# Routing of a mixture of experts moved from VectorE to GpSimd beside the first group of work

## The edit

The scores of token 0 come from plain float32 matmuls on a kept copy `h0` of token 0, in place of a trip of the logits through DRAM. The choice, the plan, the slots and the table for all 64 rows are computed by GpSimd; ScalarE copies what it needs out of PSUM. Four ways to share out the groups of four (`CUTS`) are tried in place of 16, and a rounding trick replaces the comparison with a row of steps. In the first group VectorE forms all the rests (before, GpSimd formed every second weight rest and all activation rests). The routing of the first 16 rows, and the loads of the first group's `h`, stand one quad earlier. The row sums stand at unit 11 of the first group (before: 10), the weights of the tokens at unit 14 (before: 13).

```diff
-CUTS = (FOURS + 1) ** 2
+CUTS = ((0, 4, 8), (4, 4, 4), (4, 8, 0), (8, 0, 4))
+ROUND = 12582912.0
...
@@ sync
-                if q == EARLY_Q + 9:
+                if q == EARLY_Q + 8:
                     sp.wait_ge(early_routed, 2)
...
                     load_h(0)
+                if q == EARLY_Q + 9:
                     e = sp.value_load(table[0:1, NSLOT:NSLOT + 1], min_val=0, max_val=E - 1)
                     for u in range(RING):
                         load_w(e, u)
@@ gpsimd
+            def choose_all():
+                pool.wait_ge(s_gl, 32)
+                pool.wait_ge(ratio_done, 1)
+                link(pool.tensor_scalar(add, gate_last[:, :], ratio, None, ALU.mult))
+                link(pool.tensor_tensor(add, add, gate_bias[:, :], ALU.add))
+                pool.wait_ge(noted, 1)
+                link(pool.tensor_tensor(score, found, add, ALU.add))
...
+            def plan_groups():
+                pool.wait_ge(noted, 2)
...
+                link(pool.tensor_scalar(rest, rest, 1.0 / SLOTS, (SLOTS - 1) / 2.0 / SLOTS, ALU.mult, ALU.add))
+                link(pool.tensor_scalar(rest, rest, ROUND, ROUND, ALU.add, ALU.max))
+                link(pool.tensor_scalar(plan[:, 0:E, :], rest, ROUND, None, ALU.subtract))
...
+            def plan_slots():
...
+                for e in range(E):
+                    last = pool.tensor_scalar(hot[e], slot_no[:, :], slot[:, e:e + 1], None, ALU.is_equal)
+                link(last)
+                for e in range(E):
+                    last = pool.tensor_tensor(rows[e], hot[e], rel[:, :], ALU.mult)
+                last.then_inc(row_in, 1)
+            def keep_rows():
+                pool.wait_ge(noted, 3)
+                link(pool.tensor_tensor(row_of, row_of, spare[0:1, SLOTS:NSLOT], ALU.add))
+                pool.tensor_copy(table[0:1, SLOTS:NSLOT], row_of).then_inc(routed, 1)
...
                 if first:
-                    for u in range(11):
-                        if u + 3 in POOL_UNITS:
-                            split_w(u + 3)
-                        if 1 <= u <= KC:
-                            split_act(u - 1)
-                    pool.wait_ge(routed, 3)
+                    choose_all()
+                    plan_groups()
+                    plan_slots()
+                    keep_rows()
+                    split_next(1)
+                    split_next(3)
+                    pool.wait_ge(coefs_done, 1)
...
+            def keep_h0(q):
+                pool.wait_ge(ht_done, CONV_GROUPS * (q + 1))
+                pool.tensor_copy(h0[:, :, 4 * q:4 * q + 4], ht[:, q % 2].rearrange("p (b k) c -> p k b c", b=4)[:, :, :, 0]).then_inc(h0_done, 1)
@@ scalar
-                    if first and u == 2:
-                        load_logits(B)
+                    if first and u == 2:
+                        act.wait_ge(fold_mm, 2)
+                        act.activation(found, bank[3][0:B, 0:E], ACT.Copy).then_inc(noted, 1)
+                    if first and u == 3:
+                        load_logits()
+                    if first and u == 5:
+                        act.wait_ge(pick_mm, 2)
+                        act.activation(tot, bank[5][:, 0:E], ACT.Copy)
+                        act.activation(place, bank[5][0:B, 8:8 + E], ACT.Copy).then_inc(noted, 1)
+                    if first and u == 11:
+                        act.wait_ge(row_mm, 2)
+                        act.activation(row_of, bank[5][0:1, 256 + SLOTS:256 + NSLOT], ACT.Copy).then_inc(noted, 1)
@@ vector
-            B2_STEPS, B2_STEPS_0 = {8: (0,), 9: (1,), 10: (2,)}, {14: (0,), 15: (1, 2)}
+            B2_STEPS, B2_STEPS_0 = {8: (0,), 9: (1,), 10: (2,)}, {15: (0, 1, 2)}
-                    if not (last and u + 3 >= UNITS or first and u + 3 in POOL_UNITS):
+                    if not (last and u + 3 >= UNITS):
                         split_w(g * UNITS + u + 3, (u + 3) % 4)
-                    if 0 <= m < KC and not first:
+                    if 0 <= m < KC:
                         dve.wait_ge(act_hi_done, g * KC + m + 1)
                         dve.tensor_tensor(act_lo[:, m, 0:n], ...)
-                    if first and u == 4:
-                        choose_all()
-                    if first and u == 6:
-                        plan_groups()
-                    if first and u == 7:
-                        plan_slots()
-                    if first and u == 8:
-                        below_top()
-                    if first and u == 10:
-                        keep_rows()
-                        weigh()
+                    if first and u == 2:
+                        dve.wait_ge(fold_mm, 2)
+                        gauge(bank[4], B).then_inc(ratio_done, 1)
+                    if first and u == 9:
+                        below_top()
+                    if first and u == 10:
+                        weigh()
@@ tensor
+            def scores(to, n):
+                pe.wait_ge(h0_done, n // 4)
+                for k in range(KC):
+                    pe.matmul(to, h0[:, k, 0:n], gate_raw[:, k, :], start=(k == 0), stop=(k == KC - 1))
...
                     if first and u == 2:
...
+                        scores(bank[3][0:B, 0:E], B)
                         sums(bank[4], B)
-                    if first and u == 6:
+                    if first and u == 5:
                         pe.wait_ge(pick_in, 2)
+                        pe.wait_ge(logits_done, QUADS)
                         count(REST, B)
-                    if first and u == 10:
+                    if first and u == 11:
                         pe.wait_ge(row_in, 2)
+                        pe.wait_ge(noted, 2)
...
```

More of the change, by code:

```diff
@@ L53, in fits @@
 def fits():
-    cuts = [(i, j, FOURS - i - j) for i in range(FOURS + 1) for j in range(FOURS + 1 - i)]
-    large = lambda n, f: max(0, -(-(n - FEW * f) // SLOTS))
-    return all(any(large(a - SLOTS, cut[0]) + large(b, cut[1]) + large(2 * B - a - b, cut[2]) <= SIXES - 1 for cut in cuts)
+    large = lambda n, few: max(0, -(-(n - few) // SLOTS))
+    enough = lambda *n: any(sum(map(large, n, cut)) <= SIXES - 1 for cut in CUTS)
+    return all(enough(a - SLOTS, b, 2 * B - a - b) and enough(b, a - SLOTS, 2 * B - a - b) and enough(b, 2 * B - a - b, a - SLOTS)
                for a in range(-(-2 * EARLY // E), B + 1) for b in range(B - a, B + 1))
@@ L105, in build @@
         group_no = sb("group_no", [P, GROUPS - 1])
-        steps = sb("steps", [P, MOST])
-        plan = sb("plan", [P, 2 * E, CUTS])
-        rank = sb("rank", [P, CUTS])
+        plan = sb("plan", [P, 2 * E, len(CUTS)])
+        rank = sb("rank", [P, len(CUTS)])
+        h0 = sb("h0", [P, KC, B])
         coefs = sb("coefs", [P, NSLOT // 2])
@@ L140, in build @@
         hg_hi, hg_lo = (hg_hi_even, hg_hi_odd[:, :, :]), (hg_lo_even, hg_lo_odd[:, :, :])
+        HOT, ROW, SEL, REST = 1296, 2060, 860, 872
+        r = lambda a, n, rows=B: route[0:rows, a:a + n]
+        lge, exe = [r(64 * e, C) for e in range(E)], [r(192 + 64 * e, C) for e in range(E)]
+        vis, txt, ratio = r(384, 1), r(385, 1), r(386, 1)
+        add, score, best = r(388, E), r(391, E), r(394, 1)
+        top, low, t0, t1 = r(400, C), r(464, C), r(528, C), r(592, C)
+        v0, v1, rd = r(656, C), r(720, C), r(784, C)
+        g10, g20, g21 = r(850, 1), r(851, 1), r(852, 1)
+        wins, sel, first, second, rest_sel = r(856, E), r(SEL, E), r(864, E), r(868, E), r(REST, E)
+        tot, place = r(880, E, P), r(884, E)
+        found, row_of = r(888, E), r(2852, NSLOT - SLOTS, 1)
+        rest = r(1912, E * len(CUTS), P).rearrange("p (e c) -> p e c", e=E)
+        take = r(3008, 2 * E * len(CUTS), P).rearrange("p (e c) -> p e c", c=len(CUTS))
+        cost, pick, top_pick = r(1962, len(CUTS), P), r(1978, len(CUTS), P), r(1990, 1, P)
+        fav, lead, is_top, their_slot = r(2020, E, P), r(2023, 1, P), r(2024, E, P), r(2027, 1)
+        own = r(1996, 2 * E, P)
+        ahead = r(2002, 2 * E, P)
+        own2, ahead2 = (t.rearrange("p (a e) -> p a e", a=2) for t in (own, ahead))
+        in_large, start, shift_few, few = r(2008, E), r(2011, E), r(2014, E), r(2017, E)
+        slot = r(904, E)
+        wt = [r(912 + P * e, P) for e in range(E)]
+        hot = [r(HOT + NSLOT * e, NSLOT) for e in range(E)]
+        rows = [r(ROW + NSLOT * e, NSLOT) for e in range(E)]
+        ge0, ge1 = r(1720, GROUPS - 1, P), r(1750, GROUPS - 1, P)
         zz = sb("zz", [P, 2, N])
@@ L349, in _ @@
             pool.iota(group_no[:, SIXES - 1:GROUPS - 1], [[FEW, FOURS]], base=0, channel_multiplier=0, **kw)
[L351 to L358, removed]
+            for e in range(E):
+                for i, share in enumerate(CUTS):
+                    pool.memset(plan[:, E + e, i:i + 1], float(share[e]))
+            for t in (ahead2[:, :, 0:1], early[:, :], early_slot[:, :]):
+                link(pool.memset(t, 0.0))
+            pool.iota(rank[:, :], [[-1, len(CUTS)]], base=len(CUTS), channel_multiplier=0, **kw).then_inc(consts, 1)
             def split_h(s):
```

(165 more changed lines are left out.)

32 lines of the change are left out of this document (8 added, 24 removed).

## The computation

```python
out = conv(x, weight, padding=4, groups=4) + (c @ c_weight.T)[:, :, None] + bias[None, :, None]   # h
ratio = mean|h[:, 19:, :]| / (mean|h[:, :19, :]| + 1e-8)              # per row
gate_scores = softmax(concat([h, ratio]) @ gate_w + gate_b)           # 64 x 64 x 3
top_val, top_idx = top_k(gate_scores, 2)
top_val = top_val / (sum(top_val) + 1e-8)
for i in range(2):
    j = top_idx[:, 0, i]                                              # token 0 decides for the row
    moe_out += top_val[..., i:i+1] * expert_out[j, row]               # expert: h @ w1 + b1, tanh/gelu/silu, @ w2 + b2
return x + moe_out
```

## Where the time went without the edit

| what | value |
|---|---|
| median of three runs | 1651.65 us (1651.42 to 1652.27) |
| the profiled execution's own time | 1652.93 us |
| its span in the trace | 1651.2 us |
| TensorE (PE) busy | 1623.4 us, 98% of the span |
| VectorE (DVE) busy | 1221.7 us, 74% |
| ScalarE (ACT) busy | 984.4 us, 60% |
| GpSimd (POOL) busy | 179.7 us, 11% |
| TensorE's waits for the x rest (line 935 on line 334) | 6.3 us in 4 waits, the longest 3.9 us |
| TensorE's wait for the choice (964 on 697) | 1.8 us, once |
| TensorE's wait for the slots (1009 on 743) | 3.5 us, once |
| issue of the first group's six h loads by SyncE, in the chain | from 125.85 to 133.86 us |

### Profiler output for the unedited kernel

One profiled execution on the slowest core, in us unless ns is written; L12 is line 12 of the kernel. 1 busy time (PEld: TensorE's weight loads), 2 busy tenths in 40 slices (PEclk: granted clock), 3 DMA queues, 4 the chain that ended last, 5 costly groups with the idle time before them and its releaser, 6 DMA issues.

```text
span 1651.2 us, 27445 instructions
## 1 busy us (share of the span) xinstructions
PE 1623.4 (98%) x8320; PEld 1441.0 (87%) x8320; DVE 1221.7 (74%) x1673; ACT 984.4 (60%) x1487; POOL 179.7 (11%) x129
## 2 busy tenths in 40 slices
PE   7999899999999999999999999999999999999998
PEld 5777889989889899898898988989989889898887
DVE  6898788668676686776866867768677686686886
ACT  5767556547556475574664755646557466475664
POOL 7567420000000000000000000000000000000000
PEclk9999999999999999999999999999999999999999
DMA  7977987657466575675765756656557476565865
GB/s 258 381 286 262 335 303 225 192 181 233 164 200 200 185 221 173 196 224 170 207 195 182 229 165 203 200 189 210 177 189 235 161 214 192 184 211 177 267 231 166
DMA packets 110937, 353.83 MB, mean 214 GB/s; under 512 B 14672, under 2 KB 14896, under 8 KB 110640
## 3 DMA queue, kind: packets, MB, share of 16 engines
q1 hardware_dynamic: 109152, 352.24, 66.2%
q10 hardware_dynamic: 1744, 1.10, 0.2%
HBM read 298.67 MB, written 71.40 MB: 224 GB/s over the span
## 4 chain that ended last, share of the span: by engine, by line
PE 86%; DVE 6%; DMA 3%; issue 1%; SPq 1%; ACT 1%; POOL 1%; ACTq 0%; DVEq 0%
PE bank L1038 42%; PE bank L1026 41%; PE bank L935 2%; DMA logits<-logits_park 1%; DVE ht L600 1%; DMA w_raw<-in_w_dram 1%; DVE hg_lo_odd L606 1%; POOL x_lo L334 1%; DVE w_lo L831 1%; DMA h_park<-ht 1%; SPq L195 1%; DVE w_lo L606 0%; PE bank L951 0%; PE bank L940 0%; DMA logits_park<-logit_out 0%
## 5 line engine op out<-in xcount | busy, mean ns | idle before, releaser
L478 ACT ACTIVATE w_hi<-w_raw 128x1024 fp32r<-128x1024 f32 x368 | 390.4, 1062 | 388.2 <-PE bank L1038 352.4
L831 DVE TENSOR_TENSOR w_lo<-w_raw,w_hi 128x1024 fp32r<-128x1024 f32 x360 | 439.1, 1221 | 198.6 <-ACT w_hi L478 198.0
L1026 PE MATMUL bank<-h_hi,w_hi 128*128 128x384 f32 (+1 forms) x1472 | 482.4, 328 | 0.8 <-DVE h_lo L827 0.8
L1026 PE MATMUL bank<-h_hi,w_lo 128*128 128x384 f32 (+1 forms) x1472 | 482.0, 327 | 0.0
L1026 PE MATMUL bank<-h_lo,w_hi 128*128 128x384 f32 (+1 forms) x1472 | 481.9, 327 | 0.0
L1038 PE MATMUL bank<-w_hi,act_hi 128*128 128x512 f32 x1056 | 418.6, 396 | 0.8 <-DVE w_lo L831 0.8
L1038 PE MATMUL bank<-w_hi,act_lo 128*128 128x512 f32 x1056 | 417.9, 396 | 0.0
L1038 PE MATMUL bank<-w_lo,act_hi 128*128 128x512 f32 x1056 | 417.9, 396 | 0.0
L1026 PEld LDWEIGHTS bank<-h_hi,w_hi 128*128 128x128 f32 x1472 | 277.1, 188 | 2.3 <-issue 1.2
L1026 PEld LDWEIGHTS bank<-h_lo,w_hi 128*128 128x128 f32 x1472 | 277.1, 188 | 1.0
L1026 PEld LDWEIGHTS bank<-h_hi,w_lo 128*128 128x128 f32 x1472 | 277.1, 188 | 0.0
(11 more groups left out here) (180 smaller groups left out, 1209.9 us busy)
## 6 DMA issues: line engine op xcount, KB each, us to landing
w_raw<-in_w_dram SPq DMA_DIRECT2D x368, 512.0 KB, 4.1
h_raw<-h_park SPq DMA_DIRECT2D x132, 256.0 KB, 3.0
out_dram<-acc SPq DMA_DIRECT2D x128, 256.0 KB, 2.9
acc<-out_dram SPq DMA_DIRECT2D x126, 256.0 KB, 3.7
x_raw<-in_xs_dram SPq DMA_DIRECT2D x32, 516.0 KB, 8.9
h_park<-ht SPq DMA_DIRECT2D x16, 1024.0 KB, 6.2
h_park<-zeros SPq DMA_DIRECT2D x6, 256.0 KB, 8.4
out_dram<-zeros SPq DMA_DIRECT2D x6, 256.0 KB, 8.6
```

The costliest lines, as they stand in the source:

```text
L478: act.activation(w_hi[:, r, :], w_raw[:, r, :], ACT.Copy).then_inc(w_hi_done, 1)
L831: dve.tensor_tensor(w_lo[:, r, :], w_raw[:, r, :], w_hi[:, r, :].bitcast(f32), ALU.subtract).then_inc(w_lo_done, 1)
L1026: last = pe.matmul(bank[L1_BANK + u % 2][:, 0:size(g) * C], a[:, w, k * P:(k + 1) * P], b[:, 0:size(g), k * C:(k + 1) * C], start=(k + i = ...
```

## Measured

The kernel needs nearly the same time, 0.42% more.

The changed kernel takes 1659.62 us (median of 6 runs, 1656.82 to 1661.47), the kernel before 1652.27 us (6 runs beside it): ratio 1.0042, 95% interval 1.0029 to 1.0055, so it is slower by some 7 us, 0.4%. 1646.1 us was forecast, with 1651.5 us as the upper end of the range.

The account below looks back on a forecast made before the run. TensorE was taken to bound the kernel; 1651.65 - 8.8 (first group) - 2.5 (h loads) + 5.0 (second group's wait) + 0.8 (small matmuls) = 1646.1 us, range 1640 to 1651.5.

Parts of the forecast that it names:

- Idle time and clock in the first group, 8.8 us back: First group: TensorE's waits for expert choice (1.82 us) and slots (2.55 + 0.99) end, with the clock dip (3.4): 8.8 us gained.
- the seven that the prediction counted: First group: VectorE gets seven weight rests, with eight activation rests, as it does in every later group.
- GpSimd's steps, 5 us for the choice and 15 for plan and slots, in spans of 12 and 25 us: First group: some 35 linked GpSimd steps, 0.4 us each, fit the three units before the count and six before the row sums.
- the busy VectorE that the prediction allowed for: First group: a linked small GpSimd step, 0.22 us plus a gap, was estimated at 0.4 us beside a busy VectorE.
- A new wait of 5 us at the second group's start: Second group's start: row sums one unit later delay its loads; 26 us needed against five units, 21 us, so 5 us lost.
- Loads of h a quad sooner, 2.5 us back: End of convolution: earlier first-group h loads keep ScalarE from stalling before the last x split; wait and low clock return 2.5 us.
- The strongest way to slower: First group: 1 us GpSimd steps make TensorE wait 5 us at count, 10 at row sums: 1657 us; slower overall 0.12.

## Looking back

### Why the prediction was wrong

**The main cause.** The kernel became slower because the copies of token 0, 0.24 us each, stand in GpSimd's queue in front of the next x split (the forming of the rest of the next quad's x), and wait there for VectorE's transposes of their own quad. Put into the kernel before with nothing else of the change, the copies cost 0.64% (10.6 us). With the copies moved behind the next x split, and the last one between the first two weight rests, the changed kernel took 1649.05 us, 0.24% less than before (0.9976, 0.9964 to 0.9987). The two numbers add up to the measured loss: +0.64% - 0.24% = +0.40%, against +0.42%.

**How the time is lost.** It has two parts. In the convolution, each x split begins behind the copy. In a quad of the kernel before, the two splits lay over one of VectorE's two rests (2.97 and 1.18 us); now they lie over both (2.39 and 2.79), and VectorE's spare microsecond of the quad is gone. When VectorE then does the routing of the first 16 rows (about 6 us each time, from 72.5 and from 92.3 us), there is nothing to catch up with. By the last shift matmul of each quad the changed kernel is within 0.3 us of the one before at 77.7 us, 1.5 us behind at 87.3 and 3.4 us behind at 106.9, and so it stays: the convolution ends at 153.70 in place of 150.28 us. Between 82 and 116 us TensorE waits 1.4 us for the routing of the first 16 rows and 1.5 us for x rests in the changed kernel, and for neither in the kernel before, nor with the copies moved. Behind the convolution, the last copy waits for the last transposes, and the rests of h and of the first weights stand behind it, so TensorE waits another 3.2 us before the first group. With only that last copy moved, the kernel took 1654.2 us, 0.32% less than the changed kernel; this is more than the wait, and in that trace the low clock at the second group's start is gone too (1.00 from 236 to 244 us).

**The step that failed.** The prediction added up what the first group, the last quad's loads and the second group's start give and take. The sum had no term for the copies at all, and they cost 10.6 us where they stood alone. Of GpSimd it counted the routing steps beside the first group, not the one instruction per quad that the change put into its queue during the convolution. The trace of before had the rows to price it: GpSimd's x splits waited 39.8 us in 14 waits for the rounded x, which looks like room, but a copy that waits for the transposes uses that room up and moves all that follows it: in the changed kernel GpSimd waited 46.0 us in front of its 16 copies, and 0.2 us for the rounded x. The rest of the sum came out nearly right: it stood at 5.5 us faster, and with the copies moved the kernel was 3.8 us faster than the one before.

**Idle time and clock in the first group, 8.8 us back.** Right but for 0.8 us. The waits for the choice (1.82 us) and for the slots (3.5 us) shrank to one of 0.8 us, the clock of 0.55 and 0.59 behind the second went to 1.00, and the first group, up to the second's first matmul and with the new wait there, takes 76.8 in place of 81.8 us. VectorE took over six weight rests, not the seven that the prediction counted; nothing in its sum hung on that.

**GpSimd's steps, 5 us for the choice and 15 for plan and slots, in spans of 12 and 25 us.** The choice fits and plan and slots miss by 0.8 us, for both were priced too low, at 0.4 us a step. The choice took 6.9 us (176.93 to 183.8), plan and slots 22.7 us (189.3 to 212.0). From the choice to the slots six single steps on at most 19 values per partition took 1.06 to 1.73 us, and each ends within 0.15 us of the end of one of VectorE's weight rests. Two of them with their rests:

```profile
193.18 1.51 POOL L437 TENSOR_SCALAR route<-route 128x1 f32<-128x1 f32 x1
...
193.39 1.22 DVE L863 TENSOR_TENSOR w_lo<-w_raw,w_hi 128x1024 fp32r<-128x1024 f32 x1
...
201.72 1.22 DVE L863 TENSOR_TENSOR w_lo<-w_raw,w_hi 128x1024 fp32r<-128x1024 f32 x1
...
201.97 1.06 POOL L454 TENSOR_SCALAR route<-route 64x3 f32<-64x3 f32 x1
```

So the busy VectorE that the prediction allowed for costs more than it allowed. The 0.8 us wait at the row sums is what that cost.

**A new wait of 5 us at the second group's start.** Nearly right. The wait is 2.4 us, and the second group's first half then runs at a clock of 0.77 and 0.80 for a while and takes 35.13 in place of 33.55 us: 2.4 + 1.6 = 4.0 us, of which the kernel before had 0.8.

**Loads of h a quad sooner, 2.5 us back.** Not in the changed kernel: the last quad took 12.2 us before and after. ScalarE now waited 2.8 us for the last x, loaded behind h, in place of 3.6 us for h, but that does not set the time. The last x was rounded at 138.98 us, and GpSimd came to its split only at 139.92 us, behind a copy of token 0 and two h rests, which could have run from 134.84 us on, where the split before them ended:

```profile
137.22 0.24 POOL L506 COPY h<-ht 128x32 f32<-128x32 f32 x1 [2.37 <-DVE ht L721]
137.41 2.55 POOL L387 TENSOR_TENSOR h_lo<-h_raw,h_hi 128x512 fp32r<-128x512 f32 x2
139.92 5.72 POOL L360 TENSOR_TENSOR x_lo<-x_raw,x_hi 128x1032 fp32r<-128x1032 f32 x2
```

So the copies took this gain as well. Putting the loads back left the time where it was (1660.39 us). With the copies moved and the loads early, the last quad took 8.4 us, 3.8 us less than before.

**The strongest way to slower.** GpSimd's steps beside the first group were named, at 1 us each. That is not what happened: TensorE did not wait at the count of the choices and waited 0.8 us at the row sums. That the 1657 us given for it lie near the measured 1659.62 is luck.

**What is left.** From 300 to 1500 us the two kernels do the same work, TensorE is busy throughout and the granted clock is 1.00 in both; the trace has 6032 matmuls before and 6021 in the changed kernel. Eleven fewer are 0.18%, 2 us. From the second group's first matmul to the end it is 1415.2 us before and 1419.1 in the changed kernel, 1417.0 to 1418.5 in four further runs of edited kernels, among them the kernel before with the copies (1418.0). Of these 3.9 us, 1.6 are the low clock at the second group's start. So some 2 of the 5.7 us between the two spans are a difference of pace between executions, and not the change's; the cause of it stays open. That the rests and steps that are slowed beside the other engine are a matter of the two engines' access to memory, and not of some other thing that happens at the same time, was not tried by itself.

### What to carry to other kernels

An engine that is often idle still has an order: before you put a small instruction into its queue, ask what it waits for and what stands behind it, not how long it runs. Put it behind the work that others wait for, even one round late. And where two engines slow each other, moving one by some microseconds can take away the spare time of the other, which shows only when something must be caught up with.

### What the hardware showed that I had not expected

A GpSimd x split slows VectorE's rests from 1.18 us to 2.4 to 3.0 us, and it can hold up a step on three values as long as a whole split. In the changed kernel GpSimd's two splits run from 72.80 us for 4.86 us (so they end near 75.2 and 77.7 us), and VectorE's routing has meanwhile:

```profile
73.04 2.23 DVE L746 SCALAR_TENSOR_TENSOR route<-gate_last,route,gate_bias 16x3 f32<-16x3 f32 x1
75.30 0.15 DVE L747 TENSOR_TENSOR route<-bank,route 16x3 f32<-16x3 f32 x1
75.48 0.14 DVE L748 TENSOR_REDUCE route<-route 16x1 f32<-16x3 f32 x1
75.66 2.03 DVE L749 TENSOR_SCALAR route<-route 16x3 f32<-16x3 f32 x1
```

The two long steps end where the splits end, 75.27 and 77.69 us; the two between them take 0.15 us. With the copies moved, one VectorE rest took 5.73 us (126.91 to 132.64): GpSimd had a split, a copy and two h rests one behind the other until 131.55 us, and the rest ended 1.1 us behind them. The other way round, GpSimd's copy takes 0.23 us beside VectorE's sum and 1.25 us beside a VectorE rest, to whose end it lasts (60.56 and 60.46 us, with the copies moved). The Trainium skill's page "SBUF — State Buffer", section "Who interferes with whom", states that a VectorE instruction with two inputs in SBUF contends with a GpSimd instruction that reads SBUF, and that their shared ports are an exclusive lock; of VectorE's modes that use both ports it adds that whoever issues first has the pair for the whole instruction while the other is blocked. This trace agrees with it for the first long step, which has two inputs in SBUF and issued behind the split: 2.23 us for 16x3 values, to the end of the split. The second long step has one such input and a scalar, and for it the trace stands alone.
